# First pass: the normalised input is split to fp16 in rows and turned by DMA transposes

### What is the reference?

```python
# layer 0: group norm in 4 groups, a 2048x2048 matrix in tensor-train form, bias
x = x + _L0_conv_ref(_gn(x), L0_conv_core0, L0_conv_core1, L0_conv_core2, L0_conv_bias)
# layer 1: 3x3 convolution, batch norm over all images, relu
x = x + _L1_conv_ref(_gn(x), L1_conv_lin_w, L1_conv_lin_b, L1_conv_gamma, L1_conv_beta)
# layer 2: two rounds of an edge-weighted 7x7 blur, threshold
x = x + _L2_conv_ref(_gn(x))
# layer 3: as layer 1
x = x + _L3_conv_ref(_gn(x), L3_conv_lin_w, L3_conv_lin_b, L3_conv_gamma, L3_conv_beta)

def _gn(v, G=4, eps=1e-5):
    g = v.reshape(B_, G, C_ // G, H_, W_)
    m = jnp.mean(g, axis=(2, 3, 4), keepdims=True)
    s = jnp.var(g, axis=(2, 3, 4), keepdims=True)
    return ((g - m) / jnp.sqrt(s + eps)).reshape(v.shape)
```

### Which lines change?

The normalised tile is written in groups of 512 columns into two buffers. ScalarE rounds each group to fp16 in rows (x_hi), GpSimd subtracts to get the low half in rows (x_lo), and the DMA queue of SyncE turns each half of a group, 128x512 values, with a DMA transpose straight into xT_hi and xT_lo: eight a tile. TensorE signals in group n=3 each quarter of xT that it has read; its transposes of the normalised input, ScalarE's and VectorE's reading of them from PSUM are gone. On SyncE's queue the transposes of tile t+1 come first in a turn, then the store of x1, the load of x, and the stores of y1 and its statistics, which came first before.

```diff
@@ -391,7 +391,8 @@
             return ctx.enter_context(nc.semaphore(name))
 
         xs = sb("p1_x", [P, 2, FEAT])
-        xhat = sb("p1_xhat", [P, FEAT])
+        xhat = sb("p1_xhat", [P, 2, GF])
+        x_hi, x_lo = sb("p1_x_hi", [P, FEAT], F16), sb("p1_x_lo", [P, FEAT], F16)
         x1 = sb("p1_x1", [P, FEAT])
         x1hat = sb("p1_x1hat", [P, FEAT])
         xT_hi = sb("p1_xT_hi", [P, BLOCKS, P], F16)
@@ -423,9 +424,10 @@
         x_rooted = sem("p1_x_rooted")
         xhat_done = sem("p1_xhat_done")
         x_biased = sem("p1_x_biased")
-        tr0 = sem("p1_tr0")
-        tr0_hi = sem("p1_tr0_hi")
-        tr0_lo = sem("p1_tr0_lo")
+        x_hi_done, x_lo_done = sem("p1_x_hi_done"), sem("p1_x_lo_done")
+        xT_in = [sem(f"p1_xT_in{g}") for g in range(GROUPS)]
+        xT_read = sem("p1_xT_read")
+        turn_clear = sem("p1_turn_clear")
         tt_done = sem("p1_tt_done")
         x1_done = sem("p1_x1_done")
         x1_moments = sem("p1_x1_moments")
@@ -452,17 +454,32 @@
             sp.dma_start(xs[:, 0], x[0]).then_inc(x_in[0], 16)
             sp.dma_start(xs[:, 1], x[1]).then_inc(x_in[1], 16)
 
+            def turn_x(t):
+
+                for g in range(GROUPS):
+                    sp.wait_ge(x_lo_done, t.times(4, g + 1))
+                    sp.sem_inc(turn_clear, 1)
+                    if g < GROUPS - 1:
+                        need(sp, xT_read, t.times(3, g - 2))
+                    else:
+                        need(sp, tt_done, t.times(4))
+                    sp.sem_inc(turn_clear, 1)
+                    for out, rows in ((xT_hi, x_hi), (xT_lo, x_lo)):
+                        sp.dma_start_transpose(out=out[:, 4 * g:4 * g + 4, :], in_=group(rows, g)).then_inc(xT_in[g], 16)
+
             def slot(t):
+                if exists(t + 1, tiles):
+                    turn_x(t + 1)
+                if exists(t, tiles):
+                    sp.wait_ge(x1_done, t.times(4, 4))
+                    sp.dma_start(x1_out_d[t.times(1)], x1[:]).then_inc(x1_stored, 16)
+                if exists(t, tiles) and exists(t + 2, tiles):
+                    sp.dma_start(xs[:, t.place(2)], x[t.times(1, 2)]).then_inc(x_in[t.place(2)], 16)
                 if exists(t - 1, tiles):
                     sp.wait_ge(y1_done, t.times(4))
                     sp.dma_start(y1_out_d[t.times(1, -1)], y1[:].rearrange("p w k -> p (w k)")).then_inc(y1_stored, 16)
                     sp.wait_ge(y1_stats, t.times(1))
                     sp.dma_start(stats_d[t.times(1, -1)], y_st[:].rearrange("p c s -> p (c s)")).then_inc(st_stored, 16)
-                if exists(t, tiles):
-                    sp.wait_ge(x1_done, t.times(4, 4))
-                    sp.dma_start(x1_out_d[t.times(1)], x1[:]).then_inc(x1_stored, 16)
-                if exists(t, tiles) and exists(t + 2, tiles):
-                    sp.dma_start(xs[:, t.place(2)], x[t.times(1, 2)]).then_inc(x_in[t.place(2)], 16)
 
             slots(sp, slot, -1, 2, tiles - 3, tiles)
             sp.wait_ge(x1_stored, 16 * tiles)
@@ -483,6 +500,11 @@
                 pool.wait_ge(x_vared, t.times(1, 1))
                 pool.tensor_tensor(x_rstd[:], x_var[:], power[:], ALU.pow).then_inc(x_rooted, 1)
 
+            def low_x(t, g):
+                pool.wait_ge(x_hi_done, t.times(4, g + 1))
+                need(pool, xT_in[g], t.times(32))
+                pool.tensor_tensor(group(x_lo, g), xhat[:, g % 2, :], group(x_hi, g), ALU.subtract).then_inc(x_lo_done, 1)
+
             def root_x1(t, g):
                 pool.wait_ge(x1_moments, t.times(4, g + 1))
                 pool.tensor_tensor(x1_var[:, g:g + 1], x1_mv[:, g, 1:2], eps[:, g:g + 1], ALU.add).then_inc(x1_vared, 1)
@@ -495,9 +517,13 @@
                     root_x(t + 1)
                 if cur:
                     root_x1(t, 1)
+                if nxt:
+                    for g in range(GROUPS):
+                        low_x(t + 1, g)
+                if cur:
                     root_x1(t, 2)
                 if nxt:
-                    pool.wait_ge(xhat_done, t.times(1, 2))
+                    pool.wait_ge(xhat_done, t.times(4, 8))
                     pool.tensor_tensor(xs[:, (t + 1).place(2)], xs[:, (t + 1).place(2)], bias[:], ALU.add).then_inc(x_biased, 1)
                 if cur:
                     root_x1(t, 3)
@@ -521,10 +547,12 @@
                 need(pe, x1_done, t.times(4, n - 1))
                 for k in range(BLOCKS):
                     if n == 0 and k % 4 == 0:
-                        pe.wait_ge(tr0_lo, t.times(4, k // 4 + 1))
+                        pe.wait_ge(xT_in[k // 4], t.times(32, 32))
                     for i, (a, b) in enumerate(((xT_hi, w_hi), (xT_hi, w_lo), (xT_lo, w_hi))):
                         last = nc.tensor.matmul(tt_ps[n % 2][:], a[:, k, :], group(b[:, k, :], n),
                                                 start=(k == 0 and i == 0), stop=(k == BLOCKS - 1 and i == 2))
+                    if n == 3 and k % 4 == 3 and k < BLOCKS - 1:
+                        last.then_inc(xT_read, 1)
                 last.then_inc(tt_done, 1)
 
             def slot(t):
@@ -532,9 +560,6 @@
                 if cur:
                     for n in range(1, 4):
                         tt(t, n)
-                if nxt:
-                    pe.wait_ge(xhat_done, t.times(1, 2))
-                    transposes(tr_ps, lambda k: xhat[:, P * k:P * k + P], tr1_lo, lambda j: t.times(4, j - 3), tr0)
                 if prv:
                     for n in range(4):
                         need(pe, y1_done, t.times(4, n - 5))
@@ -552,8 +577,7 @@
                     tt(t + 1, 0)
                 if cur:
                     pe.wait_ge(x1hat_done, t.times(4, 4))
-                    transposes(tr_ps, lambda k: blocks_of(x1hat[:])[:, :, k], tr0_lo,
-                               lambda j: t.times(4, j + 5 if nxt else j + 1), tr1)
+                    transposes(tr_ps, lambda k: blocks_of(x1hat[:])[:, :, k], tr1_lo, lambda j: t.times(4, j - 3), tr1)
 
             slots(pe, slot, -1, 2, tiles - 3, tiles)
 
@@ -562,10 +586,10 @@
             def slot(t):
                 cur, nxt, prv = exists(t, tiles), exists(t + 1, tiles), exists(t - 1, tiles)
                 if nxt:
-                    for j in range(4):
-                        act.wait_ge(tr0, t.times(4, 4 + j + 1))
-                        act.activation(xT_hi[:, 4 * j:4 * j + 4, :], tr_ps[j][:].rearrange("p (k b) -> p k b", k=4),
-                                       ACT.Copy).then_inc(tr0_hi, 1)
+                    for g in range(GROUPS):
+                        act.wait_ge(xhat_done, t.times(4, 5 + g))
+                        need(act, xT_in[g], t.times(32, 32))
+                        act.activation(group(x_hi, g), xhat[:, g % 2, :], ACT.Copy).then_inc(x_hi_done, 1)
                 if prv:
                     need(act, y1_stored, t.times(16, -16))
                     need(act, y1_stats, t.times(1, -1))
@@ -594,11 +618,10 @@
 
             def norm_x(t):
                 dve.wait_ge(x_rooted, t.times(1, 1))
-                need(dve, tr0, t.times(4))
                 for g in range(GROUPS):
-                    last = dve.tensor_scalar(group(xhat[:], g), group(xs[:, t.place(2)], g), x_mv[:, g, 0:1],
-                                             x_rstd[:, g:g + 1], ALU.subtract, ALU.mult)
-                last.then_inc(xhat_done, 1)
+                    need(dve, x_lo_done, t.times(4, g - 1))
+                    dve.tensor_scalar(xhat[:, g % 2, :], group(xs[:, t.place(2)], g), x_mv[:, g, 0:1],
+                                      x_rstd[:, g:g + 1], ALU.subtract, ALU.mult).then_inc(xhat_done, 1)
 
             def residual(t, g):
 
@@ -641,9 +664,6 @@
                     norm_x1(t, 1)
                     residual(t, 3)
                     norm_x1(t, 2)
-                if nxt:
-                    for j in range(4):
-                        low(t + 1, j, xT_lo, xT_hi, tr0_hi, tr0_lo)
                 if cur:
                     norm_x1(t, 3)
                 if prv:
```

### What does the profiler show before the change?

The page is one execution under the profiler, slowest core; times in us unless marked ns, Lnnn a source line. Parts: engine busy times, 40 slices in busy tenths (PEclk is TensorE's granted clock), DMA queues, the critical chain, the costliest instruction groups (busy, mean ns, idle before and its releaser), DMA issues. The chain is left out here.

```text
span 6625.1 us, 86912 instructions
## 1 busy us (share of the span) xinstructions
PE 5951.9 (90%) x30376; PEld 3270.2 (49%) x30376; DVE 3602.7 (54%) x6989; ACT 2630.3 (40%) x4163; POOL 1417.0 (21%) x1615
## 2 busy tenths in 40 slices
PE   7999999999999999999995999999999999997000
PEld 5555555555555555555552555555555555554000
DVE  5333333333333333333335888888888888886333
ACT  2111111111111111111114777777777777774777
POOL 1111111111111111121112333333333333331000
PEclk9999999999999999999997999999999999999555
DMA  0111111111111111111113333333233332321999
GB/s 34 58 58 58 66 69 58 58 58 58 58 58 69 67 58 58 58 58 58 62 61 106 112 106 111 103 103 114 103 115 102 103 115 102 115 90 68 388 425 403
DMA packets 117744, 683.95 MB, mean 103 GB/s; under 512 B 30728, under 2 KB 35080, under 8 KB 35336
## 3 DMA queue, kind: packets, MB, share of 16 engines
q1 hardware_dynamic: 117392, 679.48, 27.6%
HBM read 340.74 MB, written 338.69 MB: 103 GB/s over the span
## 5 line engine op out<-in xcount | busy, mean ns | idle before, releaser
L526 PE MATMUL p_tt<-tt_hi,p_xT_hi 128*128 128x512 f16 x4096 | 1553.0, 379 | 21.1 <-issue 19.9
L526 PE MATMUL p_tt<-tt_lo,p_xT_hi 128*128 128x512 f16 x4096 | 1552.8, 379 | 0.0
L526 PE MATMUL p_tt<-tt_hi,p_xT_lo 128*128 128x512 f16 x4096 | 1552.6, 379 | 0.0
L609 DVE SCALAR_TENSOR_TENSOR p_x<-p_tt,p_x 128x512 f32<-128x512 f32 x256 | 177.1, 692 | 1747.2 <-PE p_tt L526 1747.2
L855 PE MATMUL p_f<-p_mask,p_blur 128*128 128x512 f32 x2048 | 966.3, 594 | 1.0 <-ACT p_fsq L949 1.0
L861 PE MATMUL p_q<-p_sq,p_blur 128*128 128x512 f32 x2048 | 962.4, 592 | 1.4 <-ACT p_sq L965 1.4
L567 ACT ACTIVATE p_xT_hi<-p_tr 128x512 f16<-128x512 f32 x256 | 132.6, 602 | 1991.1 <-PE p_tr L516 1991.1
L526 PEld LDWEIGHTS p_tt<-tt_hi,p_xT_hi 128*128 128x128 f16 x4096 | 400.9, 98 | 493.1 <-issue 24.3
L526 PEld LDWEIGHTS p_tt<-tt_hi,p_xT_lo 128*128 128x128 f16 x4096 | 400.8, 98 | 483.6 <-issue 0.6
L526 PEld LDWEIGHTS p_tt<-tt_lo,p_xT_hi 128*128 128x128 f16 x4096 | 400.9, 98 | 469.9 <-issue 0.3
L861 PEld LDWEIGHTS p_q<-p_sq,p_blur 128*128 128x128 f32 x2048 | 389.0, 190 | 491.6 <-issue 472.6
(11 more groups left out here) (123 smaller groups left out, 9010.4 us busy)
## 6 DMA issues: line engine op xcount, KB each, us to landing
x_rows<-p_x SPq DMA_DIRECT2D x128, 1024.0 KB, 4.8
y_rows<-p_y SPq DMA_DIRECT2D x128, 1024.0 KB, 3.9
p_y<-y_rows SPq DMA_DIRECT2D x128, 1024.0 KB, 7.8
p_x<-x_rows SPq DMA_DIRECT2D x128, 1024.0 KB, 7.1
p_x<-in_x_dram SPq DMA_DIRECT2D x64, 1024.0 KB, 6.8
out_dram<-p_relu SPq DMA_DIRECT2D x64, 1024.0 KB, 9.1
y_stats<-p_y_st SPq DMA_DIRECT2D x128, 24.0 KB, 1.5
p_bias<-in_L_conv_bias_dram SPq DMA_DIRECT2D x1, 1024.0 KB, 4.8
```

The source lines that it names most:

```text
L526: last = nc.tensor.matmul(tt_ps[n % 2][:], a[:, k, :], group(b[:, k, :], n), start=(k == 0 and i == 0), stop=(k == BLOCKS - 1 and i == 2))
L609: dve.scalar_tensor_tensor(group(x1[:], g).rearrange("p (n k) -> p n k", k=W), tt_ps[g % 2][:].rearrange("p (k n) -> p n k", k=W), 1.0 / T ...
```

### How fast was the old version?

| | before |
|---|---|
| time, median of 3 runs | 6624.98 us (6621.29 to 6625.52) |
| profiled execution | 6626.84 us, span 6625.1 us |
| TensorE busy over the span | 5951.9 us (90%) |
| TensorE busy from 1500 to 1900 us, in the first pass | 397.15 of 400 us, granted clock 1.00 |
| VectorE, ScalarE, GpSimd busy in that stretch | 156.14, 52.16, 67.49 us |
| DMA there | 17% of 16 engines, 64 GB/s |

### What was expected?

The prediction took TensorE, which never rests in the first pass, as the bound. 6625 us less 112 us for the removed transposes, with added DMA transposes hidden, gave 6513 us, range 6495 to 6640.

### Did it help?

Faster: a run takes 1.6% less time than it did.

The changed kernel takes 6516.51 us (median of 4 runs, 6516.36 to 6516.59) against 6624.19 us (4 runs, 6621.29 to 6625.52): 107.7 us less, a ratio of 0.9838 with an interval of 0.9825 to 0.985. The profiled executions have spans of 6625.1 and 6514.3 us; in them the last product of the first pass starts at 3476.96 us before and at 3370.13 us after, so 106.8 us of the gain are made within that pass.

A forecast was written before the change was run, and what follows sets the result against it.

The forecast's parts named there:

- Each tile gives 1.75 us, 64 tiles 112 us: First pass, TensorE: removing 16 fp32 transposes between last product and convolution saves 1.75 us a tile, 112 us in all.
- "few microseconds" of the first tile: Start of the first pass: the first tile fills a few microseconds later; no exact size was given.
- ScalarE's and GpSimd's share is done before the last product group starts: Rounding in rows and low half end before group n=3, as the normalisation starts 8.7 us before that group.
- Room of 23 us a tile for eight transposes, from the first quarter freed to the last quarter read: From 2.6 us into group n=3 to next tile's group n=0: about 23 us for 1 MB, 2.9 us a transfer.
- A transposing DMA may be four times slower than a plain store and still hide: DMA transposes of a tile: a plain 1 MB store lands in 4.8 us; four times slower was claimed still hidden.
- break-even near 3.1 us for each 128 KB: DMA transposes: near 3.1 us for each 128 KB transfer, the change would neither gain nor lose.
- The slowness that was feared: DMA transposes at 5 us each: 40 us a tile against 23, kernel about 7,600 us; chance of slower 0.26.
- the prediction's sum: Whole kernel: 6625 us less 112 us of removed TensorE transposes, about 6513 us, with the DMA transposes hidden.

### Why was the prediction right?

The main cause is shown: TensorE was the bound of the first pass without a pause, and the change takes 16 fp32 transposes a tile, 1.75 us, out of its order. With those transposes alone put back into the changed kernel, unread, the time was 6624.75 us, that of the kernel before, and with all DMA transposes after the first tile's left out it was 6516.2 us, that of the changed kernel. So the gain is TensorE's time, and beyond the first tile its replacement costs TensorE nothing.

- *Each tile gives 1.75 us, 64 tiles 112 us.* The 1.75 us was right: the turn went from 52.51 to 50.76 us. Only the count was off by a little. The first tile's transposes on TensorE did not go straight into a gain, because that tile must now be normalised, split, turned by DMA and landed before anything can start: its first product starts at 93.28 us instead of 90.94. So 63 turns of 1.75 us, 110.2 us, less 2.3 us: 107.9 us, against 107.7 measured. That it fits so closely is partly chance: in a run whose first tile is handled alike that first product started at 91.88 us. The "few microseconds" of the first tile were named and left out of the sum, which makes the difference between the predicted 6513 and the measured 6516.5 us.
- *ScalarE's and GpSimd's share is done before the last product group starts.* Right, but only just for GpSimd: it ended at 1754.02 us, 1.7 us ahead of that group, as VectorE has to wait for it between the second and the third column group.
- *Room of 23 us a tile for eight transposes, from the first quarter freed to the last quarter read.* Right: the first is issued 2.6 us into the group that frees the buffer, and the last quarter is read 22.8 us after that. The eight are issued in 11.5 us and landed in 12.7, so they use little more than half.
- *A transposing DMA may be four times slower than a plain store and still hide, with break-even near 3.1 us for each 128 KB.* The slowness that was feared did not come: each held the queue 1.2 us and landed in 2.4 to 2.5 us. Not limited by the release of the buffer, as in the first tile, 1 MB took 11.9 us from first issue to last landing, against 5.0 us of a plain store of the same size, 2.4 times as long. No row of the kernel before priced a DMA transpose, so that it came out this cheap was a judgement that held, not something the prediction worked out. The break-even was too hopeful for a queue that is filled to that point: with every transpose made twice, a tile's sixteen took 23.7 us, 2.96 us for each of the eight that are used, and the kernel took 6688 us, 64 us more than before the change. By the prediction's sum it should have been near 6513 + 64 x 0.7 = 6558 us. What the sum lacked showed in that run: beside 69 us of waits on the transposes, 53 us more of other waits of TensorE, and 52 us because its products ran slower, at a granted clock of 0.50 after pauses of some 5 us. That run also moved twice the data in transposes; eight slow transposes of the plain amount were not tried.

### What carries over to other kernels?

Where one engine is busy without a pause, work that another unit can do in the shadow is worth its full time on that engine, tile by tile; count the first tile apart, since there the replacement's latency is in the open. Before moving work to a queue, find the release and the first need of the buffer that it fills: here 23 us of room for 12.7 us of transposes, and it was enough although they are 2.4 times slower than a plain store. Do not spend the room to the last microsecond: the run with every transpose made twice overdrew it by about 1 us a tile and cost 2.7 us a tile (172 us in 64), though not all of that is due to the overdraft (53 us of it are waits of another kind, whose cause is open).

### What did the runs show of the hardware?

- A DMA transpose of 128x512 fp16 values from SBUF to SBUF holds SyncE's queue for 1.19 to 1.27 us as a rule, now and then about 2 us (at most 2.5), and in the median lands 2.4 to 2.5 us after its issue. 128 KB in 1.2 us are about 107 GB/s. With sixteen a tile, one after the other, the DMA moved 88 GB/s while its engines were busy for 0.49 of the time: the one queue set the pace. The Trainium skill (Advanced Engine Details and Errata, X-Bar Transpose (TRN2)) says that transposing DMAs are as fast as regular ones, with 350 to 400 GB/s expected; this trace does not agree, for transfers of this size issued one by one from one queue: the plain 1 MB store beside them landed in 5.0 us, some 210 GB/s with its latency.
- DMA transposes beside fp16 matmuls did not slow them: the first pass took 3277.3 us with all of them and 3277.4 us with the first tile's alone, TensorE busy 3254.6 and 3254.0 us.
- TensorE's granted clock fell to 0.50 of 2.4 GHz, the lower of its levels, around pauses of 4.0 to 5.5 us; after a pause of 0.94 us a product still took 0.39 us as before. At the lower level products of 512 columns followed each other at 0.43 us instead of 0.215. The Trainium skill (TensorE: Matmul & The Clock Gate, Wait — 56ns, not 53.3ns?) gives 426.7 and 215.7 ns for the two levels, and the trace agrees.
- With twice as many DMA transposes, 14 waits of TensorE that the profile puts down to "issue" grew from 1.4 to 5.2 us each. The loop makes 15 rounds of four tiles, so it goes back to its start 14 times, and in the changed kernel the waits stand some 204.7 us apart, four turns. They did not follow the number of transposes: with three times as many they were 3.8 us each. In the stretches looked at they went roughly with what the DMA did meanwhile: 1.4 us with a DMA share of 0.00 in the changed kernel, 3.9 and 3.4 us with 0.52 and 0.66 in the run with three times as many, 5.4 us with 0.86 in the run with twice as many. That the program's own code then arrives late behind the other transfers would fit, but it was not tried and stays open.
